# Token tiles normalised on chip, class products in column groups and keys by quarters in an eight-core transformer kernel

## The chip, the cores and the metric

One Trainium2 chip, 8 NeuronCores, in two dies of four. Every core runs the same program on 4 of the 32 images and, for the class token's last product, on its own 128 columns. The metric is the device time of the slowest core in microseconds, median of the runs.

## What is computed

Cut to what matters, per image (128 tokens and one class token, width 1024):

```python
h = tok(log_dt, Lambda, x, 1024)               # [32, 128, 1024], a sum over 64 complex exponentials per token
h = concat([cls_tok, h], axis=1)               # 129 rows per image
n = layernorm(h)
q, k, v = n @ wq.T, n @ wk.T, n @ wv.T         # 32 query heads, 8 key and value heads of 32
attn = softmax(causal(rope(q) @ rope(k).T / sqrt(32)))
h = h + (attn @ v) @ wo.T
h = h + layernorm(h) @ sum(alphas * bases).T   # 4 bit planes of 1024 x 1024 with row factors
```

With 129 keys the mask by best chunks of the reference allows all causal keys: the first 128 positions are always allowed, and so are the last 128.

## The kernel before, in words

The work is written out by hand for the five engines (TensorE is PE, VectorE DVE, ScalarE ACT, GpSimd POOL, SyncE SP); each walks its own list in order and waits on semaphores. There are two stages.

`prelude` makes the tokens and the weights of the last product. The tokens come in 16 steps of 8 tokens x 4 images. In step i POOL and DVE write the factors (L416, L417, L676 to L680), PE multiplies them into PSUM (L718), ACT evicts them (L493) into one of three buffers, the last step into `last_tokens`, and SP stores them to `x_tok` in DRAM (L336). Rows come back from there as tiles of 32 tokens x 4 images with a row per token, 128 x 1024 (`load_rows`, L92). There are four such quarters. The class token's row and the first two quarters are normalised by ACT inside the step loop (L507 to L524, with the power on POOL, L404, at the steps that START, SQUARE, NORM and RSTD say), turned by PE (L737, after the steps in TURN_AFTER) and split into high and low parts in fp32r by ACT (L487) and DVE (L663): `th`, `tl` for tokens, `ch`, `cl` for the class token. Between the steps PE also makes the weights of the last product (L698), and SP stores them to `wf`. A weight panel is 1024 x 256 in fp32; panel 0 holds values, 1 keys, 2 to 5 queries, 6 to 9 the output projection, 10 to 13 the last product. A panel is loaded into one of two stage buffers, and its high part (ACT) and low part (DVE or POOL) are written to `w0`, `w1`, `wh2`, `wh3` and so on; the buffer is free for the next panel but one when the low part is made (L1006).

`transformer` follows the list that `schedule` writes (L758), which each engine walks for its own part. Its head, L772 to L774: statistics and norms of quarters 2 and 3 (`ns`, `n`), the class token's key and value products (`ck`, `cv`, three fp32r products per block of 128, the class column broadcast to 128 weight columns, L1359), their turns (`ckt`, `cvt`, L1364), the keys in two halves of 256 token columns for each of two head blocks (`kp` and `k`, `key_part`, L1325), the turns of quarters 2 and 3 (`x`, L1352), the splits of panels 2 to 4 (`split`, `low`), four query products (`q`, 512 moving columns) and the first value products (`v`). A product is `three`, L1314: for each of 8 blocks high x high, high x low, low x high, 24 matmuls. The rest is attention in 8 units (scores L1412, exponentials L1139, turns L1423, probabilities by values L1440), with the other query and value products, the output projection and the last product in between.

The last 32 rows of quarter 3 are the last token step. They go to DRAM and back (L1003) before DVE can take the statistics of quarter 3 (L1169).

## Time and profile before

| what | us |
|---|---|
| median of 2 runs | 320.04 (318.99 and 321.08) |
| the profiled execution | 319.46 |
| its slowest core, core 1, first to last instruction | 317.7 |
| the other cores | 310.7 to 315.9 |
| PE busy on core 1 | 265.5 |
| DVE, ACT, POOL busy | 206.8, 163.8, 154.0 |

Times in rows are microseconds from the first instruction of the core. A row of the timeline is start, length, engine, line, operation, output and inputs with their shapes, and in brackets how long the engine had been idle before it and what ended that. PEld are the weight loads of PE, which run beside its products. An fp32 product stands in the trace as two passes, each with its load; an fp32r product as one.

### The profile page before, as it was taken

What the parts mean: (1) busy time and instruction counts of PE and PEld (TensorE: products, weight loads), DVE (VectorE), ACT (ScalarE), POOL (GpSimd) and SP (SyncE); (2) the same over time, 40 slices, a digit from 0 to 9 for tenths busy, and PEclk for the clock granted to TensorE, in tenths of its full rate; (3) what the DMA queues carried; (4) which work ended last, traced back from release to release, by engine and by line L of the source; (5) the groups of instructions that cost most, each with busy time, mean ns of one, the idle gap of its engine ahead of it and who ended that gap; (6) DMA issues with size and microseconds to landing.
All of it is one profiled execution on the core that took longest, in us unless ns stands there. A gap on an engine that the chain in (4) does not pass through costs nothing.

```text
span 317.7 us, 7669 instructions; the slowest of 8 cores (310.7 to 317.7 us)
## 1 busy us (share of the span) xinstructions
PE 265.5 (84%) x3084; PEld 239.0 (75%) x3084; DVE 206.8 (65%) x373; ACT 163.8 (52%) x446; POOL 154.0 (48%) x127
## 2 busy tenths in 40 slices
PE   0086437876699999999999599999999989999996
PEld 0086437765599988997877288877887879999996
DVE  1999978799846554277869966896897654421111
ACT  2899805488515030057868658877987624200000
POOL 3568999899910565822596762100010437660000
PEclk9998757999599999999999879999999999999999
DMA  6938999666483682303034123000000030511111
GB/s 203 352 76 315 337 268 316 199 203 136 118 228 105 164 264 103 134 0 129 21 118 134 55 78 135 2 2 0 3 3 0 2 132 2 182 38 50 35 50 52
DMA packets 17203, 37.66 MB, mean 119 GB/s; under 512 B 9840, under 2 KB 12432, under 8 KB 13840
## 3 DMA queue, kind: packets, MB, share of 16 engines
q1 hardware_dynamic: 15872, 28.76, 30.3%
q0 software_dynamic: 1152, 8.39, 7.6%
q8 instruction: 25, 0.41, 0.6%
q10 hardware_dynamic: 144, 0.02, 0.1%
q14 instruction: 10, 0.08, 0.1%
HBM read 24.57 MB, written 8.40 MB: 104 GB/s over the span
## 4 chain that ended last, share of the span: by engine, by line
PE 67%; DVE 9%; POOL 8%; issue 5%; ACT 5%; DMA 5%; SPq 0%; ACTq 0%; DVEq 0%; POOLq 0%
PE pI L1318 35%; PE pS L1318 16%; PE pT L1423 4%; PE pW L718 3%; PE pO L1440 2%; PE pS L1412 2%; DMA logdt<-in_log_dt 2%; PE pW L698 2%; POOL after_queries L1053 2%; POOL C L385 1%; ACT pr L1139 1%; DMA wfs<-x_tok 1%; DMA x_tok<-xk 1%; PE pI L1352 1%; POOL work L416 1%
## 5 line engine op out<-in xcount | busy, mean ns | idle before, releaser
L1139 ACT ACTIVATE pr<-pr,top 128x128 f32<-128x128 f32 x128 | 49.7, 394 | 23.5 <-DVE top L1264 23.5
L698 PE MATMUL pW<-pick,base 128*128 128x32 bf16 x768 | 20.8, 180 | 23.6 <-POOL pick L367 17.3
L1318 PE MATMUL pI<-w,th 128*128 128x256 f32 x208 | 39.2, 288 | 1.3 <-DVE x L1303 1.2
L698 PEld LDWEIGHTS pW<-pick,base 128*128 128x128 bf16 x768 | 20.2, 99 | 24.1 <-POOL pick L367 17.4
L1303 DVE TENSOR_TENSOR x<-pI,x 128x256 f32<-128x256 f32 x37 | 15.5, 420 | 32.5 <-PE pI L1318 32.5
L718 PE MATMUL pW<-work 128*64 128x64 f32 x512 | 22.4, 253 | 14.5 <-DVE work L680 8.1
L1318 PEld LDWEIGHTS pI<-w,th 128*128 128x128 f32 x208 | 32.3, 191 | 2.5 <-DVE x L1303 1.5
L718 PEld LDWEIGHTS pW<-work 128*64 128x64 f32 x512 | 20.5, 165 | 16.1 <-issue 11.8
L1091 POOL TENSOR_TENSOR rs<-rs,rope 128x512 f32<-128x512 f32 x9 | 15.5, 1723 | 30.5 <-DVE rs L1205 19.1
L1318 PE MATMUL pI<-w,tl 128*128 128x256 f32 x104 | 29.4, 282 | 0.0
L1151 ACT ACTIVATE pt<-pT 128x512 f32<-128x512 f32 x32 | 18.9, 590 | 20.0 <-PE pT L1423 16.2
L1318 PE MATMUL pI<-wh,th 128*128 128x256 f32 x96 | 29.1, 303 | 0.0
L1318 PE MATMUL pI<-wl,th 128*128 128x256 f32 x96 | 27.8, 289 | 0.0
L1318 PE MATMUL pI<-wh,tl 128*128 128x256 f32 x96 | 27.7, 289 | 0.0
L1080 POOL COPY last_tokens<-rec 128x512 f32<-128x512 f32 x8 | 6.8, 853 | 38.2 <-DVE rec L1272 38.2
L1139 ACT ACTIVATION_READ_ACCUMULATOR pr<-pr,top 128x1 f32 x128 | 24.6, 192 | 0.0
L1264 DVE TENSOR_REDUCE top<-pr 128x4 f32<-128x516 f32 x32 | 22.1, 691 | 1.1
L1260 DVE TENSOR_TENSOR pr<-pS,mask 128x512 f32<-128x512 f32 x32 | 21.5, 673 | 2.0 <-PE pS L1412 2.0
L1423 PE MATMUL pT<-ident,pr 128*128 128x128 f32 x128 | 20.1, 281 | 2.7 <-ACT pt L1151 2.6
L1318 PEld LDWEIGHTS pI<-wh,th 128*128 128x128 f32 x96 | 19.0, 198 | 4.2 <-issue 4.2
L1318 PE MATMUL pI<-th,w 128*128 128x512 f32 x64 | 20.8, 396 | 0.0
L1318 PEld LDWEIGHTS pI<-w,tl 128*128 128x128 f32 x104 | 19.9, 191 | 0.0
(245 smaller groups left out, 774.8 us busy)
## 6 DMA issues: line engine op xcount, KB each, us to landing
stage<-in_panels SPq DMA_DIRECT2D x10, 1024.0 KB, 6.3
base<-in_bases POOLq DMA_DIRECT2D x8, 1024.0 KB, 9.6
wf<-wfs SPq DMA_DIRECT2D x4, 1024.0 KB, 7.1
stage<-wf SPq DMA_DIRECT2D x4, 1024.0 KB, 5.0
x<-x_tok SPq DMA_DIRECT2D x4, 512.0 KB, 11.2
out_tokens<-x SPq DMA_DIRECT2D x16, 128.0 KB, 1.9
x_tok<-xk SPq DMA_DIRECT2D x10, 128.0 KB, 3.6
wfs<-x_tok SPq DMA_DIRECT2D x2, 512.0 KB, 4.2
```

The costliest lines, as they stand in the source:

```text
L698: last = nc.tensor.matmul(pW[n % 2 if n < LATE else 1][:, i, OB * b:OB * (b + 1)], base[n % NBASE][:, b, P * i:P * (i + 1)], pick[:, NPART ...
L718: last = nc.tensor.matmul(pK[i % 2][64 * r:64 * r + NB * NA, q * NBT:(q + 1) * NBT], G[u][:, h * NB * NA:(h + 1) * NB * NA], b[u][:, h * N ...
L1053: last = nc.gpsimd.tensor_tensor(wl[place_of(n)].rearrange("p i n -> p (i n)")[:, c], stage[n % 2][:, c], wh[place_of(n)].rearrange("p i n ...
L1080: nc.gpsimd.tensor_copy(recb.rearrange("p (m j d) -> p m j d", m=4, j=4), rec[u % 2][:].rearrange("p (j m) -> p m j", m=4).unsqueeze(3) .b ...
L1091: nc.gpsimd.tensor_tensor(both(rs[r % 2][:]), both(rs[r % 2][:]), sin, ALU.mult).then_inc(sin_done, 1)
L1139: last = nc.scalar.activation(v, v, ACT.Exp, scale=-1.0, bias=top[par][:, 4 * j + m:4 * j + m + 1], accum_out=sums[par][:, 4 * j + m:4 * j ...
L1151: nc.scalar.activation(pt[j][:], pT[:], ACT.Copy).then_inc(pt_copied, 1)
L1260: V_.tensor_tensor(v, four(pS[j]), mask[:].unsqueeze(1).broadcast_to([P, 4, T]), ALU.add).then_inc(masked, 1)
L1264: V_.tensor_reduce(tops(top[par], j), with_zero(pr[par], j), AX.X, ALU.min).then_inc(top_ready, 1)
L1303: V_.tensor_tensor(res, bank[:, 0:PW], res, ALU.add).then_inc(item_taken, 1)
L1318: last = nc.tensor.matmul(out, lhs(a, i), rhs(b, i), start=(i == blocks.start and k == 0), stop=(i == blocks.stop - 1 and k == 2))
L1423: last = nc.tensor.transpose(pT[:, m * T:(m + 1) * T], pr[u % 2][:, c:c + T], ident[:])
```

## The change

It has these parts:

- The last 32 rows aren't loaded from DRAM. Their statistics are taken where they lie, in `last_tokens` (128 partitions, which are 2 token parities x 4 images x 16 parts of a row, by 4 token pairs x 64). DVE sums (steps `("d", SUM)` and so on), PE adds the 16 parts of a row by a product with a block matrix (`blocks`, a new constant), DVE centres, ACT squares, DVE sums, PE adds, POOL takes the power, DVE scales, and PE turns them with eight fp32 products. Quarter 3 keeps 96 rows for the way over DRAM (LAST_ROWS).
- The class products `cv` and `ck` are 8 fp32 matmuls each, straight from the raw panel in its stage buffer and the class column `c32`, block i in column group i mod 4; a product with `share` (1/32) adds the groups and turns the result.
- The keys are made by quarters: eight runs of `key_part` with 128 columns instead of four with 256.
- Panels 2 and 3 are loaded into the probability buffers `pr`; panel 4 goes to stage 0 when the low part of panel 0 is made, which moves from POOL, at the end of the prelude, to DVE behind the second query product.
- In the prelude: the rows of quarters 0 and 1 get buffers of their own, ACT's norms of these two move by one step, so that the norm of quarter 1 stands behind the eviction of step 14; the low parts of quarter 1 stand on DVE ahead of the low part of the key panel; a store and a load of SP and a split of ACT move by some steps.

```diff
-    SQUARE, NORM, RSTD = 1, 2, 5
+    SQUARE, NORM, RSTD = 1, (2, 3, 3), 5
-    SPLIT_AFTER = (9, 5)
+    SPLIT_AFTER = (10, 5)
-    STORE_AFTER = {1: 2, 6: 3}
-    ROWS_AFTER = {4: 0, 9: 1, 12: 2}
+    STORE_AFTER = {1: 2, 9: 3}
+    ROWS_AFTER = {4: 0, 8: 1, 12: 2}
...
-        rows = [mem["xn"][0]] + [wfs[t % 2][:].rearrange("p i n -> p (i n)")[:, 0:D] for t in range(2)]
+        rows = [mem["xn"][0]] + [sb(f"rows{t}", [P, D]) for t in range(2)]
...
-            pool.wait_ge(mem["split_high"], 2)
-            pool.wait_ge(key_low, 1)
-            G_.tensor_tensor(mem["w0"][:, 1].rearrange("p i n -> p (i n)"), mem["stage"][0][:],
...
             for i in range(STEPS):
-                if i == LOW_AFTER:
-                    low_parts(0)
...
+            low_parts(1)
             dve.wait_ge(mem["split_high"], 1)
             V.tensor_tensor(mem["w1"][:, 1].rearrange("p i n -> p (i n)"), mem["stage"][1][:],
...
-            low_parts(1)
...
-    s = [("ns", 2), ("n", 2), ("ns", 3), ("ck",), ("kp", 0), ("n", 3)] + x(2) + [("kp", 1)] + x(3) + [("split", 2)]
-    s += [("cv",), ("ckt",), ("cvt",), ("low", 2), ("k", 0), ("split", 3), ("k", 1), ("q", 0), ("low", 3), ("q", 1)]
+    s = [("cv",), ("ck",), ("kp", 0, 0), ("d", SUM), ("kp", 0, 1), ("d", CENTRE), ("ns", 2), ("kp", 1, 0), ("d", SQUARES), ("kp", 1, 1)]
+    s += [("d", VARIANCE), ("n", 2), ("d", NORMAL), ("ns", 3)] + x(2) + [("kp", 2, 0), ("kp", 2, 1), ("n", 3), ("d", PARTS), ("split", 2)] + x(3)
+    s += [("low", 2), ("cvt",), ("ckt",), ("k", 0), ("split", 3), ("k", 1), ("q", 0), ("low", 3), ("q", 1), ("low", 0)]
...
+        stage_of = lambda n: pr[n - K_PANEL - 1][:, 0:IC * PW] if n in (K_PANEL + 1, K_PANEL + 2) else stage[n % 2][:]
...
-            load_rows(sp, mem, io, range(STEPS - 1, STEPS), xn[1], mem["rows_loaded"][1])
             for n in range(2, PANELS):
 
-                sp.wait_ge(split_low, n - 1)
+                if n == K_PANEL + 1:
+
+                    for k in range(2):
+                        sp.wait_ge(mem["wf_stored"][k], 32)
+                elif n == K_PANEL + 3:
+                    sp.wait_ge(value_low, 1)
+                    sp.wait_ge(class_ready, 1)
+                elif n == K_PANEL + 4:
+                    sp.wait_ge(mem["key_panel_low"], 1)
+                    sp.wait_ge(class_ready, 2)
+                elif n > K_PANEL + 4:
+                    sp.wait_ge(split_low, n - 3)
...
-            def key_part(block, quarters):
+            def key_part(block, quarter):
...
-                    last = three(bank[:, 0:KVW], lambda k, i: C[k][:, i, 0:1].broadcast_to([P, P]), lambda k, i: W[k][:, i, :])
...
                     for kb in range(2):
-                        last = nc.tensor.transpose(bank[:, P * kb:P * (kb + 1)], row[:, P * kb:P * (kb + 1)], ident[:])
+                        last = nc.tensor.matmul(bank[:, 2 * kb:2 * kb + 2], row[:, P * kb:P * (kb + 1)],
+                                                mem["share"][:].broadcast_to([P, 2]), start=True, stop=True)
+                    if kind == "cvt":
+                        last = nc.tensor.matmul(bank[:, KVW:2 * KVW], mem["share"][:].broadcast_to([P, P]), row[:],
+                                                start=True, stop=True)
...
                 elif kind == "kp":
+                    _, quarter, block = step
                     pe.wait_ge(mem["key_panel_low"], 1)
-                    pe.wait_ge(mem["early_low"], 6)
-                    key_part(step[1], KEY_PARTS[0])
+                    if quarter < 2:
+                        pe.wait_ge(mem["early_low"], 2 * quarter + 2)
+                        pe.wait_ge(mem["tokens_evicted"], STEPS)
+                    else:
+                        pe.wait_ge(item_taken, ITEM["x", 2, 1] + 1)
+                    key_part(block, quarter)
+                elif kind in ("cv", "ck"):
+                    raw = V_PANEL if kind == "cv" else K_PANEL
+                    bank = item_banks[6 + raw]
+                    pe.wait_ge(mem["class_column_ready"], 2)
+                    pe.wait_ge(panel_loaded[raw], 16)
+                    for i in range(IC):
+                        rows = slice(CW * (i % 4), CW * (i % 4) + CW)
+                        last = nc.tensor.matmul(bank[rows, 0:KVW], mem["c32"][:, i:i + 1].broadcast_to([P, CW]),
+                                                stage[raw][:, PW * i:PW * (i + 1)], start=(i < 4), stop=(i >= 4))
+                    last.then_inc(class_ready, 1)
+                elif step == ("d", SUM):
+                    pe.wait_ge(tokens_summed, 1)
+                    nc.tensor.matmul(pI[0][:, 0:4], mem["blocks"][:], total4, start=True, stop=True).then_inc(tokens_mean, 1)
...
```

How the change moves instructions is told by three pieces of the order in which they stand; the lines are those of each kernel.

PE before, from the turn of quarter 1 to the first query product; pI, pS are PSUM banks, th and tl the parts of the tokens, w1 the key panel, wh2 the first query panel:

```order
L737 MATMUL pW1<-ident,wfs1 128x128 [waits p_low_ready,p_rows_ready]
...
L1318 MATMUL pI1<-w1,ch 128x256 [waits p_low_ready,p_evicted,p_key_panel_low,const_loaded]
...
L1318 MATMUL pS2<-th,w1 128x4x64 [waits p_low_ready,p_key_panel_low]
...
L1352 MATMUL pS0<-ident,xn0 128x128 [waits xn_ready]
...
L1318 MATMUL pS3<-th,w1 128x4x64 [waits p_low_ready,p_key_panel_low]
...
L1352 MATMUL pI0<-ident,xn1 128x128 [waits xn_ready]
...
L1318 MATMUL pS0<-w0,ch 128x256 [waits split_low,item_taken]
...
L1364 MATMUL pS1<-ident,last_tokens 128x128 [waits item_taken]
...
L1364 MATMUL pI0<-ident,last_tokens 128x128 [waits item_taken]
...
L1318 MATMUL pS2<-th,w1 128x4x64 [waits p_key_panel_low]
...
L1318 MATMUL pI1<-th,wh2 128x512 [waits split_low,item_taken]
```

The rows of one product alternate between its high and low parts and are left out behind the first.

PE now, the same stretch; pT and pO are the two banks of attention's turns and values, rows1 the rows of quarter 1:

```order
L736 MATMUL pW1<-ident,rows1 128x128 [waits p_low_ready,p_rows_ready]
...
L1504 MATMUL pT<-stage0,c32 32x256 [waits panel_loaded0,p_high_ready,const_loaded]
...
L1405 MATMUL pS2<-th,w1 128x4x32 [waits p_evicted,p_low_ready,p_key_panel_low]
...
L1509 MATMUL pI0<-pt1,blocks 128x4 [waits tokens_summed]
...
L1519 MATMUL pI0<-ident,pt0 64x64 [waits tokens_normal]
...
L1442 MATMUL pI1<-ident,xn0 128x128 [waits xn_ready]
...
L1405 MATMUL pS2<-th,w1 128x4x32 [waits item_taken,p_key_panel_low]
...
L1442 MATMUL pS1<-ident,xn1 128x96 [waits xn_ready]
...
L1449 MATMUL pT<-share,pt2 128x2 [waits class_copied,share_ready]
...
L1405 MATMUL pS2<-th,w1 128x4x32 [waits tokens_low,item_taken,p_key_panel_low]
...
L1405 MATMUL pI1<-th,wh2 128x512 [waits split_low,item_taken]
```

The key runs are half as wide and twice as many, the class products stand ahead of all of them, and the products of quarter 2 follow directly on that quarter's turn.

DVE now, from the rotary of the first query product (L1268, L1269) to the first value; wl3, w0 and w1 take the low parts of panels 3, 0 and 4:

```order
L1268 TENSOR_TENSOR QT<-pI1,rope 128x512 [waits roped,item_ready]
L1269 STREAM_SHUFFLE rs0<-pI1 128x512
L1326 TENSOR_TENSOR wl3<-pr1,wh3 128x2048 [waits split_high]
L1268 TENSOR_TENSOR QT<-pS0,rope 128x512 [waits roped,item_ready]
L1269 STREAM_SHUFFLE rs1<-pS0 128x512
L1319 TENSOR_TENSOR w0<-stage0,w0 128x2048 [waits split_high]
L1268 TENSOR_TENSOR QT<-pS1,rope 128x512 [waits roped,item_ready]
L1269 STREAM_SHUFFLE rs0<-pS1 128x512
L1326 TENSOR_TENSOR w1<-stage0,w1 128x2048 [waits split_high]
L1268 TENSOR_TENSOR QT<-pI0,rope 128x512 [waits roped,item_ready]
L1269 STREAM_SHUFFLE rs1<-pI0 128x512
L1381 TENSOR_TENSOR V<-pI1,pt2 128x256 [waits item_taken,item_ready]
```

Before, the row of L1319 isn't there; the rest stands in the same order.

SP before, from the last token rows to the tiles x that the output projection adds to:

```order
L336 DMA x_tok<-last_tokens 128x4x64 [waits p_evicted]
L99 DMA xn1<-x_tok 96x1024 [waits tok_stored1,tok_stored2,tok_stored0,p_turned]
...
L99 DMA xn1<-x_tok 32x1024 [waits tok_stored2,tok_stored1,tok_stored0]
L1009 DMA stage0<-in_panels 128x2048 [waits split_low]
L1009 DMA stage1<-in_panels 128x2048 [waits split_low]
...
L1012 DMA x<-x_tok 128x1024 x4
```

Each panel waits for the low part of the panel two before it, and the last token step's 32 rows come ahead of all.

SP now, from panel 2 to panel 5:

```order
L1052 DMA pr0<-in_panels 128x2048 [waits p_wf_stored1,p_wf_stored0]
L1052 DMA pr1<-in_panels 128x2048
L1052 DMA stage0<-in_panels 128x2048 [waits class_ready,value_panel_low]
L1057 DMA x<-x_tok 128x1024 [waits tok_stored2,tok_stored1,tok_stored0]
L1057 DMA x<-x_tok 128x1024 x3
L1052 DMA stage1<-in_panels 128x2048 [waits class_ready,p_key_panel_low]
```

The rows' load is gone, panels 2 and 3 wait for nothing of the transformer, and panel 4 waits for the low part of panel 0 (value_panel_low).

## Rows read from the trace of the kernel before

**Rows 1.** The page: shares of the chain that ended last, by engine

```profile
PE 67%; DVE 9%; POOL 8%; issue 5%; ACT 5%; DMA 5%; SPq 0%; ACTq 0%; DVEq 0%; POOLq 0%
```

**Rows 2.** That chain in order of time, 78 to 136 us: start, length, what

```profile
80.44 2.71 POOL p_rstd L404
...
83.51 1.25 ACT wfs L524
...
84.81 1.97 PE pW L737 x8
86.78 3.29 PE pI L1318 x24
90.07 2.88 PE pS L1318 x24
92.95 0.87 PE pS L1352 x8
...
101.39 5.76 PE pS L1318 x48
107.15 5.47 PE pI L1318 x24
...
134.68 1.10 PE pS L1412 x32
```

**Rows 3.** Windows: busy time of each engine, then granted clock, DMA, GB/s

```profile
82.00:84.00 2.00, 0.63 (x12) 0.44 (x9) 2.00 (x4) 0.78 (x2) 2.00 (x2) 0.50 0.53 160
...
88.00:90.00 2.00, 2.00 (x20) 2.00 (x19) 0.95 (x2) 0.00 (x0) 0.43 (x1) 1.00 0.68 154
```

**Rows 4.** Timeline, 71 to 83 us: POOL's power, DVE's subtraction, PE's last token step

```profile
71.01 0.55 POOL L404 TENSOR_TENSOR p_rstd<-p_var,minus_half 128x1 f32<-128x1 f32 x1
...
80.46 2.28 DVE L682 TENSOR_TENSOR w<-stage,w 128x2048 fp32r<-128x2048 f32 x1
...
80.80 1.84 PE L718 MATMUL pW<-work 128*64 128x64 f32 x32 [0.89 <-ACT xk L493]
```

**Rows 5.** The same chain, 164 to 166 us: products with 32 weight columns

```profile
164.37 0.99 PE pO L1440 x8
165.36 0.84 PE pI L1386 x4
```

**Rows 6.** Timeline of PE: class turns, a token step, the class token's last product

```profile
67.38 0.68 PE L737 MATMUL pW<-ident,xn 32*128 32x32 f32 x8
68.01 1.15 PE L718 MATMUL pW<-work 128*64 128x64 f32 x32
...
281.62 0.29 PE L1318 MATMUL pS<-after_queries,ch 128*32 128x128 f32 x2
...
283.00 0.22 PE L1318 MATMUL pS<-after_queries,cl 128*32 128x128 f32 x1
```

**Rows 7.** PE's groups by shape: weights rows*columns, moving shape, count, busy us, mean ns

```profile
L1318 PEld LDWEIGHTS pS<-w,th 128*128 128x128 f32 x48 | 7.5, 192 | 0.0
L1318 PEld LDWEIGHTS pS<-after_queries,ch 128*32 128x32 f32 x16 | 1.4, 109 | 0.0
...
L737 PE MATMUL pW<-ident,xn 32*128 32x32 f32 x8 | 0.7, 225 | 0.0
```

**Rows 8.** Timeline, 96 to 99 us: quarter 3's turn and its two parts

```profile
96.53 1.03 PE L1352 MATMUL pI<-ident,xn 128*128 128x128 f32 x8
...
97.80 1.29 DVE L1251 TENSOR_TENSOR tl<-pI,th 128x512 fp32r<-128x512 f32 x2 [0.50 <-ACT th L1115]
```

**Rows 9.** Timeline, 101 to 126 us: low part of panel 2, split and low part of panel 4

```profile
101.73 2.28 DVE L1237 TENSOR_TENSOR wl<-stage,wh 128x2048 fp32r<-128x2048 f32 x1
...
110.52 1.92 ACT L1111 ACTIVATE w<-stage 128x2048 fp32r<-128x2048 f32 x1 [8.65 <-DMA stage<-in_panels]
...
123.53 0.69 DVE L1204 TENSOR_TENSOR QT<-pS,rope 128x512 f32<-128x512 f32 x1 [4.09 <-PE pS L1318]
...
124.15 0.73 DVE L1205 STREAM_SHUFFLE rs<-pS 128x512 f32<-128x512 f32 x1
124.78 2.27 DVE L1237 TENSOR_TENSOR w<-stage,w 128x2048 fp32r<-128x2048 f32 x1
```

More of the change, by code:

```diff
@@ L316, in _ @@
             store_weights(1)
-            for name in ("ident", "mask", "rope"):
+            for name in ("ident", "mask", "rope", "blocks"):
                 sp.dma_start(mem[name][:], io[name]).then_inc(mem["const_loaded"], 16)
@@ L518, in _ @@
                     nc.scalar.activation(var[r], squares[r], ACT.Identity, bias=signs[r, 10:11]).then_inc(var_ready, 1)
-                for t in after(i, NORM):
+                for t in (t for t, first in enumerate(START) if first + NORM[t] == i):
                     r = tile_rows(t)
@@ L748 @@
 FIRST_UNITS = 3
-KEY_PARTS = (slice(0, 2), slice(2, 4))
+SUM, CENTRE, SQUARES, VARIANCE, NORMAL, PARTS = range(6)
+LAST_ROWS = (QUARTER - 1) * HC * NB
 CLS = NB
@@ L844, in banks_of @@
                 continue
+            if step[0] in ("cvt", "ckt"):
+                bank[step], before[step] = (6 if step[0] == "cvt" else 7), None
+                continue
             turn = (turn + 1) % (2 if i in attention else 4)
@@ L970, in transformer @@
         panel_cols = lambda p: slice(PW * p, PW * (p + 1))
+        last_tokens = mem["last_tokens"][:, 0:HC // 2 * NBT]
+        centred, square = pt[0][:, 0:HC // 2 * NBT], pt[0][:, HC // 2 * NBT:HC * NBT]
+        total4, squares4, variance4, rstd4 = (pt[1][:, 4 * k:4 * k + 4] for k in range(4))
+        by_pair = lambda t: t.rearrange("p (q n) -> p q n", n=NBT)
+        to_pairs = lambda t: t.unsqueeze(2).broadcast_to([P, 4, NBT])
         four = lambda bank: bank[:].rearrange("p (i t) -> p i t", i=4)
+        x_rows = lambda step: LAST_ROWS if step[1] == 3 else P
         def parts_of(step):
@@ L982, in parts_of @@
             if kind == "x":
-                return [quarter_columns(t, blocks, step[1]) for t in (th, tl)]
+                return [quarter_columns(t, blocks, step[1])[:, :, :, 0:x_rows(step) // NB] for t in (th, tl)]
             return [t[:, blocks, tile_cols(step[1])] for t in (th, tl)]
@@ L992, in source_of @@
             if step[0] == "x":
-                return bank[:].rearrange("p (i h b) -> p i b h", i=4, b=NB)
+                return bank[:, 0:4 * x_rows(step)].rearrange("p (i h b) -> p i b h", i=4, b=NB)
             return four(bank)
@@ L1044, in _ @@
                                             ALU.pow).then_inc(rstd_ready, 1)
+                if step == ("low", K_PANEL + 2):
+                    pool.wait_ge(split_low, 2)
+                    for k in range(XK):
+                        pool.wait_ge(mem["tok_stored"][k], 16 * len(range(k, STEPS, XK)))
+                    pool.wait_ge(mem["rows_turned"], 6)
+                    for t in pr:
+                        nc.gpsimd.memset(t[:].rearrange("p (n k) -> p n k", k=TZ)[:, :, T:TZ], 0.0).then_inc(zeros_ready, 1)
                 if kind == "low" and step[1] not in VECTOR_SPLITS:
@@ L1286, in _ @@
                         else:
+                            V_.tensor_copy(vrow[:], bank[:, KVW:2 * KVW])
                             V_.tensor_copy(vcol[:], src).then_inc(item_taken, 1)
@@ L1323, in _ @@
             C = (ch, cl)
-            def key_part(block, quarters):
+            def key_part(block, quarter):
                 W = (wh[place_of(K_PANEL)], wl[place_of(K_PANEL)])
-                out = item_banks[BANK["k", block]][:].rearrange("p (b q h) -> p b q h", b=NB, q=4)[:, :, quarters, :]
-                rows = [t[:].rearrange("p i (b q h) -> p i b q h", b=NB, q=4)[:, :, :, quarters, :] for t in X]
+                out = item_banks[BANK["k", block]][:].rearrange("p (b q h) -> p b q h", b=NB, q=4)[:, :, quarter, :]
+                rows = [t[:].rearrange("p i (b q h) -> p i b q h", b=NB, q=4)[:, :, :, quarter, :] for t in X]
                 c = slice(P * block, P * block + P)
@@ L1346, in item @@
                     _, tile, half = step
+                    if step == ("x", 3, 1):
+                        pe.wait_ge(tokens_low, 1)
                     norm = ("n" if kind == "x" else "m", tile)
                     pe.wait_ge(xn_ready, NORMS[norm] + 1)
-                    rows = CW if kind == "y" and tile == CLS else P
+                    rows = CW if kind == "y" and tile == CLS else x_rows(step) if kind == "x" else P
                     for i in range(4):
@@ L1368, in item @@
                 elif kind == "k":
-                    last = key_part(step[1], KEY_PARTS[1])
+                    pe.wait_ge(item_taken, ITEM["x", 3, 1] + 1)
+                    pe.wait_ge(tokens_low, 1)
+                    last = key_part(step[1], 3)
                 elif kind == "q":
@@ L1450, in build @@
                "panel_loaded": [ctx.enter_context(nc.semaphore(f"panel_loaded{i}")) for i in range(2)]}
-        for name, shape in (("xc", [P, D]), ("ident", [P, P]), ("mask", [P, T]), ("rope", [P, 2 * T]), ("minus_half", [P, 1])):
+        for name, shape in (("xc", [P, D]), ("ident", [P, P]), ("mask", [P, T]), ("rope", [P, 2 * T]), ("minus_half", [P, 1]),
+                            ("share", [P, 1]), ("c32", [P, IC]), ("blocks", [P, P])):
             mem[name] = ctx.enter_context(nc.sbuf_tensor(name, shape, F32))
```

161 lines of the change are left out of this document (114 added, 47 removed).

## Prediction

> **What bounds the kernel now.** I read the share of the span by engine in the chain of waits first: 67% of it is TensorE (PE), 5% DMA [rows 1]. Then the chain in order of time over the stretch that the change rewrites [rows 2]. Up to 84.81 us it is GpSimd's (POOL) power, a normalisation on ScalarE (ACT) and, at 84.81, the turn of quarter 1, the prelude's third tile. From there to the scores of the first attention unit at 134.68 it is PE without a gap: class and key products, turns, query products, values. So in 84.81 to 134.68 what PE gets more or less to do moves the end one for one, and behind 134.68 the same chain runs on (still PE by two thirds), so I carry a shift there to the end undiminished. Last, the windows with the granted clock: it is 0.50 in 82 to 84 us and back at 1.00 only behind 88 [rows 3], that is 1.2 GHz instead of 2.4 behind a thin stretch; some 3 us of PE's work there run at half speed.
>
> I count from the first instruction of that turn to the first query product. Before: 84.81 to 107.0, 22.2 us: turn 1.6, two class products 3.5 and 2.9, class turns 0.9, four half key products at 2.87 (11.5), two turns at 0.87 (1.7).
>
> **A, the start.** PE is free at 82.64 (1.84 us from 80.80) and waits for rows that ACT normalises at 83.51, because POOL's power took 2.71 us beside VectorE's (DVE) 2.28 us subtraction of SBUF operands; the same power took 0.55 with no such neighbour [rows 2, 4]. Now DVE does the two low parts out of PSUM first, and ACT evicts step 14 ahead of its wait for the power instead of behind it. The power is then done at about 81.0, the rows at 82.5, and the turn starts as the last token step ends, at 82.65. Worth 2.15 us (0 if the power stays long).
>
> **B, class products.** Two runs of 24 become two runs of 8 fp32 products of 32 weight columns by 256, two after one another in each of four column groups. Nearest rows: the four probability products, also 32 weight columns in four groups, 512 wide, take 0.99 us together; two products of 256 in one group take 0.84 [rows 5]. Overlapping, eight take about 0.9; one after the other 3.4. I take 0.9, as the first row has their shape. The two stand where the clock is low: +0.9. Class turns become five fp32 products (eight passes of two columns, each with a 128-column load, and two of 256): about 1.4. B is 2.7 + 1.4 against 7.3: -3.2 us (upper bound +1.8).
>
> **C, keys by quarters.** This is the large term. Four runs of 24 products with 256 moving columns become eight runs of 24 with 128: 192 weight loads of 128 columns instead of 96. What does one take? A run of 256 columns has 0.12 us from start to start (2.87 / 24). If moving columns set this, half of them take half. The only fp32r products with 128 moving columns are the class token's last 24: 281.62 to 283.00 for 23 steps, 0.060 each, but they load 32 weight columns, not 128 [rows 6]. Loads: 109 ns for 32 columns and 192 for 128 in fp32r, 83 ns more for 96 columns, 0.86 ns per column [rows 7]. By that a 128-column load keeps its path busy for some 110 ns (estimate), as long as 256 columns move; at 256 the two hide each other, at 128 the load sticks out. That a load can set the pace shows in the eight class turns: only 32 moving columns, but 128 loaded, and 0.065 us each ((0.68 - 0.225) / 7) [rows 6, 7], more than the 0.060 of products that move four times as much behind a short load. So I take 0.119 per product, the pace of 256: 24 x 0.119 = 2.86 per quarter, eight quarters 22.9, C = +11.4 us. Lower bound 0.060: 1.44 per quarter, C = 0.
>
> The Trainium skill has two rules here. "TensorE: Matmul & The Clock Gate", section "LDWEIGHTS (loading the stationary operand)", puts a load at its columns over 1.2, 107 ns for 128 columns whatever moves; the trace's slope agrees, and by it alone C is 8 x 24 x 0.107 - 11.5 = +9.0. The section "Back-to-back issue gap" of the same page speaks against it: about 81 ns per product in a sustained stream of loads and products with 128 columns, which no run here shows; by it alone C is 8 x 24 x 0.081 - 11.5 = +4.1.
>
> **D, token statistics.** Two fp32 products with the block matrix, two passes each: four loads, 0.5 us. Eight fp32 64x64 products: sixteen passes at the pace of a token step, 32 in 1.15 us [rows 6]: 0.6. The last turn has 96 columns: -0.2. D = +0.9 (0.5 if all passes go at the pace of a token step, 2.2 if all twenty take 0.12). The SBUF hops between them (sum, centre, square, variance, scale) lie on DVE, ACT and POOL beside two to three microseconds of key products each, and cost nothing as long as those are long; the DMA round trip of the last 32 rows that they replace was hidden too, behind class products.
>
> **E, waits that were hidden.** Before, a half key product and a class product stood between a turn and its user. Now the keys of quarter 2 follow directly on that quarter's turn: from the start of a turn (96.53) to the end of its low parts (97.80 + 1.29) are 2.56 us [rows 8], 0.87 of it the turn: 1.7 us idle. The keys of quarter 3 follow on its turn behind the class turns only: another 0.2. E = +1.9 (between 0, if the parts are ready in the turn's own time, and 2 x 2.6).
>
> So turn to first query product takes 22.2 - 3.2 + 11.4 + 0.9 + 1.9 = 33.2, from 82.65 to 115.85, which is 8.9 us later than 107.0.
>
> **F, panel 4.** Query panels 2 and 3 go to the probability buffers early, but panel 4 goes to stage 0, which holds the value panel until DVE has taken its low part, and that now stands behind the second query product's rotary. SP's load waits for it, the x tiles behind it too; ACT's split waits for the load, DVE's low part of panel 4 for the split, and queued on DVE behind that is the rotary of query product 3, for which the second value product (its bank) and POOL's rope wait. With Q the start of the query products: second product done Q + 10.9; rotary 1.4; low part 2.3, done Q + 14.6; from the end of such a low part (101.73 + 2.28) to the split of the panel that it releases 6.5 (110.52) [rows 9], Q + 21.1; split 1.9, low part 2.3: Q + 25.4. Product 3 is done at Q + 21.8, so its rotary comes 3.5 us late, and the second value product starts at Q + 26.8 instead of Q + 24.7. Scores then start at Q + 29.7 against Q + 27.7 before: +2.0 us. Bounds: 0 if the load takes 2.1 less than in that row; +6 if it takes 4 more.
>
> **Sum.** 8.9 + 2.0 = +10.9 on the profiled execution's 319.46 (span 317.7 and 1.8 around it): 330.4. That execution stands 0.6 under the median of the two runs shown (320.04), so I leave it at 330.4.
>
> **Rivals.** First, not slower: moving columns set the pace, the load hides. For it: every longer run keeps its loads hidden, and 0.060 was seen with 128 columns; against it: the load slope and the class turns. C is 0: 330.4 - 11.4 = 319.0, no change. It decides from a pace of about 0.098 down (4.0 us fewer over 192 products), where the loss falls under 2%.
>
> Second, a pace between: the load is longer than the moving columns but is partly taken up by the two products of three that load the same weights. Halfway, at 0.090, C is 8 x 2.16 - 11.5 = +5.8 and the time 324.8, slower, but within 2%. Against it: at 256 columns the shared weights buy nothing, all steps are 0.12. (The pace of "Back-to-back issue gap" in the Trainium skill's "TensorE: Matmul & The Clock Gate" would give 323.1.)
>
> Third, faster by over 2%: the first rival, and with the gap at 82.6 gone the clock stays at 1.00 (up to 3 us of half-speed work at half price, -1.5) and panel 4 comes in time (-2.0), and the slowest core gains from the earlier rows more than core 1. 319.0 - 3.5 = 315.5; it needs 2 us more that I can't find.
>
> Fourth, slower still: column groups don't overlap for these products, because both passes of an fp32 product share a group: 2 x 2.5 = +5, 335.4. Against it: the probability products are fp32 as well.
>
> **Chances.** A measurement here tells about 2% (6.4 us) from no change. Forecast 0.62 (own range 327.5 to 332.5: paces 0.107 to 0.12, A and E each missed by a microsecond), first rival 0.18, second 0.10, third 0.04, fourth 0.06. Slower: 0.62 + 0.06; same: 0.18 + 0.10; faster 0.04. The range reaches down to the first rival's 319 and leaves out half of it, the third and the fourth, 0.19.
>
> **What would show it.** Rows of the key products with 128 columns: 0.119 us from start to start (right), 0.06 (wrong, first rival). Class products about 0.9 to 1.8 us per panel. PE starts the turn of quarter 1 without a wait for ACT's norm, near 82.6. A wait of PE of 1.7 us ahead of the keys of quarter 2, on DVE's low parts. DVE idle ahead of panel 4's low part, on ACT's split, and PE idle 2 us ahead of the second value product. The first scores near 145.5 instead of 134.68. Wrong it would be most of all if the eight quarters took under 19 us together.

## The result and the profile after

The changed kernel takes 340.07 us (median of 11 runs, 338.36 to 341.17) against 319.26 us before (10 runs): a ratio of 1.0636, 95% interval 1.0594 to 1.0677; ratios here leave out executions in which one die ran slower than the other at a lower granted clock. That is slower by 6.4%, in the direction of the forecast, but above its range (327.5 to 332.5) and above its slowest rival (335.4). The profiled execution took 338.79 us; its slowest core, core 0, spans 337.0 us, the others 322.8 (core 7) to 336.9.

The chain of waits is still TensorE (PE) by two thirds, as in [rows 1], with more of DVE. Shares by engine, from the profile's page of the changed kernel:

```profile
PE 65%; DVE 12%; POOL 9%; issue 6%; DMA 4%; ACT 4%; DVEq 0%; ACTq 0%; POOLq 0%
```

The chain in order of time over the rewritten stretch, core 0 of the changed kernel (start, length, what), which answers to [rows 2]:

```profile
83.59 1.06 PE pW L736 x8
84.65 1.00 PE pT L1504 x16
85.65 0.86 PE pO L1504 x16
86.52 2.83 PE pS L1405 x24
89.34 0.17 PE pI L1509 x2
89.51 5.41 PE pS L1405 x48
...
95.09 2.73 PE pS L1405 x24
97.83 0.62 PE pI L1519 x16
...
99.70 1.30 DVE tl L1340 x2
...
101.14 8.38 PE pS L1405 x48
...
111.51 1.06 PE pT L1452 x2
112.58 0.64 PE pO L1449 x4
113.22 10.34 PE pS L1405 x48
123.56 7.38 PE pI L1405 x24
...
139.97 6.36 DMA stage<-in_panels
...
155.03 1.10 PE pS L1533 x32
```

Read the rows with x48: each is two key runs, 48 products of the same shape. The first takes 5.41 us, the second 8.38, the third 10.34. The same work costs nearly twice as much from about 103 us on, and the first query product, 5.47 us in [rows 2], takes 7.38. The windows of that core show why (PE busy is the second number, the granted clock the one behind the five engines); they answer to [rows 3]:

```profile
98.00:101.00 3.00, 1.47 (x24) 1.17 (x20) 2.19 (x6) 1.93 (x4) 0.54 (x1) 1.00 0.01 3
101.00:104.00 3.00, 2.87 (x24) 2.90 (x24) 1.04 (x2) 1.23 (x1) 0.00 (x0) 0.91 0.03 5
104.00:107.00 3.00, 3.00 (x16) 3.00 (x15) 0.00 (x0) 0.00 (x0) 0.00 (x0) 0.50 0.00 0
...
122.00:125.00 3.00, 3.00 (x12) 2.71 (x12) 1.36 (x4) 0.00 (x0) 1.05 (x1) 0.50 0.00 0
125.00:128.00 3.00, 3.00 (x9) 2.32 (x9) 0.47 (x1) 0.00 (x0) 2.37 (x2) 0.61 0.02 5
128.00:131.00 3.00, 3.00 (x14) 2.44 (x13) 0.02 (x1) 0.00 (x0) 0.20 (x1) 1.00 0.00 0
```

The granted clock goes to 0.50 (1.2 of 2.4 GHz) behind the thin stretch at 98 to 101 us and comes back only inside the first query product, more than 20 us later, although PE is busy without a break from 104 us on. Cores 1 to 6 show the same: 0.50 behind that wait, and 1.00 again only inside the first query product. Core 7 of the same execution runs the same program with the same wait (1.66 us) and keeps 1.00. Its chain is the control:

```profile
99.72 5.55 PE pS L1405 x48
...
107.31 5.55 PE pS L1405 x48
112.85 5.51 PE pI L1405 x24
```

The difference is 2.83 us in the keys of quarter 2, 4.79 in those of quarter 3, 1.87 in the query product, and 1.7 in the turn of quarter 3 and the class turns between the two (3.70 from the end of one pair of key runs to the start of the next on core 0, 2.04 on core 7): 11.2 us.

The rest of the profile answers to [rows 4, 8, 9]. Timeline of core 0 of the changed kernel (start, length, engine, what, idle time before it):

```profile
81.33 0.58 POOL L403 TENSOR_TENSOR p_rstd<-p_var,minus_half 128x1 f32<-128x1 f32 x1
...
82.27 1.24 ACT L522 ACTIVATE rows<-rows,p_bias,p_rstd 128x1024 f32<-128x1024 f32 x1
...
83.56 1.09 PE L736 MATMUL pW<-ident,rows 128*128 128x128 f32 x8
...
101.14 0.30 PE L1405 MATMUL pS<-th,w 128*128 128x128 f32 x1 [1.66 <-DVE tl L1340]
...
146.35 1.92 ACT L1161 ACTIVATE w<-stage 128x2048 fp32r<-128x2048 f32 x1 [33.21 <-DMA stage<-in_panels]
```

POOL's power is short (0.58 against 2.71 in [rows 2]), the turn of quarter 1 stands right behind the last token step and takes 1.06 in the chain instead of 1.97, PE waits 1.66 us for the low parts ahead of the keys of quarter 2, and ACT's split of panel 4 has waited 33 us for its load, which is where [rows 9] had it wait 8.65. The class products, 1.00 and 0.86 in the chain, take what four probability products with 32 weight columns took in [rows 5].

### The profile page after: what moved, and what is told of

Same layout as the page of the kernel before. It is cut to its first block, busy times and chain, and to the rows that moved or that the text cites. A ratio compares the mean times of both kernels' runs of the same rounds, so it can differ in the third digit from the quotient of the medians.

```text
span 337.0 us, 7898 instructions; the slowest of 8 cores (322.8 to 337.0 us)
## 1 busy us (share of the span) xinstructions
PE 282.9 (84%) x3190; PEld 255.0 (76%) x3190; DVE 209.7 (62%) x377; ACT 164.5 (49%) x450; POOL 148.9 (44%) x128
## 4 chain that ended last, share of the span: by engine, by line
PE 65%; DVE 12%; POOL 9%; issue 6%; DMA 4%; ACT 4%; DVEq 0%; ACTq 0%; POOLq 0%
PE pI L1405 30%; PE pS L1405 18%; PE pT L1544 4%; PE pW L714 3%; PE pS L1533 2%; POOL work L415 2%; POOL work L416 2%; PE pO L1561 2%; DMA logdt<-in_log_dt 2%; DMA stage<-in_panels 2%; PE pW L694 2%; POOL after_queries L1103 1%; POOL C L384 1%; ACT pr L1200 1%; DVE work L676 1%
## 5 line engine op out<-in xcount | busy, mean ns | idle before, releaser
L1390 DVE TENSOR_TENSOR x<-pI,x 128x256 f32<-128x256 f32 x37 | 15.5, 420 | 31.5 <-PE pI L1405 31.5
L714 PE MATMUL pW<-work 128*64 128x64 f32 x512 | 22.1, 251 | 14.4 <-DVE work L676 8.8
L1405 PE MATMUL pS<-th,w 128*128 128x128 f32 x128 | 29.9, 332 | 1.7 <-DVE tl L1340 1.7
L1405 PEld LDWEIGHTS pS<-th,w 128*128 128x128 f32 x128 | 26.0, 248 | 2.3 <-issue 2.3
L1161 ACT ACTIVATE w<-stage 128x2048 fp32r<-128x2048 f32 x5 | 9.6, 1911 | 34.6 <-DMA stage<-in_panels 33.2
L1353 DVE TENSOR_REDUCE top<-pr 128x4 f32<-128x516 f32 x32 | 22.1, 691 | 1.1
```

Of the source, the lines that this page charges most:

```text
L714: last = nc.tensor.matmul(pK[i % 2][64 * r:64 * r + NB * NA, q * NBT:(q + 1) * NBT], G[u][:, h * NB * NA:(h + 1) * NB * NA], b[u][:, h * N ...
L1161: nc.scalar.activation(wh[place_of(n)].rearrange("p i n -> p (i n)"), stage_of(n), ACT.Copy).then_inc(split_high, 1)
L1353: V_.tensor_reduce(tops(top[par], j), with_zero(pr[par], j), AX.X, ALU.min).then_inc(top_ready, 1)
L1390: V_.tensor_tensor(res, bank[:, 0:PW], res, ALU.add).then_inc(item_taken, 1)
L1405: last = nc.tensor.matmul(out, lhs(a, i), rhs(b, i), start=(i == blocks.start and k == 0), stop=(i == blocks.stop - 1 and k == 2))
```

## Experiments

Theory 1: in this kernel the thin stretch ahead of the keys of quarter 2 lowers the granted clock, it stays low through the key runs of 128 moving columns behind it, and it comes back within runs of 256 or 512. Theory 2: the narrow products lower it by themselves, gap or no gap. Beside these stands what sets the full-clock pace of 0.114 us per product: the load, the moving columns or a fixed cost. Times are medians; the ratio is to the kernel before, run on the same chip beside it. Unless said otherwise an experiment starts from the changed kernel.

**e1_halves: part C alone undone.**

```diff
-    s = [("cv",), ("ck",), ("kp", 0, 0), ("d", SUM), ("kp", 0, 1), ("d", CENTRE), ("ns", 2), ("kp", 1, 0), ("d", SQUARES), ("kp", 1, 1)]
+    s = [("cv",), ("ck",), ("kp", 0), ("d", SUM), ("d", CENTRE), ("ns", 2), ("kp", 1), ("d", SQUARES)]
...
-                    last = key_part(step[1], 3)
+                    last = key_part(step[1], slice(2, 4))
...
-                    key_part(block, quarter)
+                    key_part(step[1], slice(0, 2))
```

> The change without part C: the keys again in four runs of 256 columns (quarters 0 and 1 behind the class products, quarters 2 and 3 behind the class turns). Theory 1 (a thin stretch lowers the granted clock, and products with 128 columns do not bring it back while products with 256 or 512 do): each run takes 2.9 us, the four about 11.6 against the 27 us that the eight took on the slowest core, and the clock, if it falls at the turns of quarters 2 and 3, is back within the key runs or at latest in the first query product. The narrower cover leaves some 2 to 3 us of new waits ahead of the turn of quarter 3: 322 to 326 us. Rival A (the clock falls by the gaps alone and comes back at its own time, whatever runs): only the full-clock part of C goes, 11.4 us: about 329 us, with the first query product still at 0.50. Rival B (the eight runs cost only what moving columns cost, the loss is elsewhere): over 335 us.

Measured 325.3 us, 1.0161 [1.0107, 1.0215]. Undoing part C gains 14.8 us, new waits included, more than its full-clock price: rival B is out, rival A (329) too. The clock still falls here, behind the now bare chain of token statistics (0.50 from 98 to 106 us on its slowest core), but it is back at 1.00 by 108 us, within the keys of quarters 2 and 3, which take 7.55 us for 48 products of 256 columns.

**e2_no_gap: the turn of quarter 2 ahead of the last key run of quarter 1.**

```diff
-    s = [("cv",), ("ck",), ("kp", 0, 0), ("d", SUM), ("kp", 0, 1), ("d", CENTRE), ("ns", 2), ("kp", 1, 0), ("d", SQUARES), ("kp", 1, 1)]
-    s += [("d", VARIANCE), ("n", 2), ("d", NORMAL), ("ns", 3)] + x(2) + [("kp", 2, 0), ("kp", 2, 1), ("n", 3), ("d", PARTS), ("split", 2)] + x(3)
+    s = [("cv",), ("ck",), ("kp", 0, 0), ("d", SUM), ("kp", 0, 1), ("d", CENTRE), ("ns", 2), ("kp", 1, 0), ("d", SQUARES), ("n", 2)]
+    s += [("d", VARIANCE)] + x(2) + [("kp", 1, 1), ("d", NORMAL), ("ns", 3), ("kp", 2, 0), ("kp", 2, 1), ("n", 3), ("d", PARTS), ("split", 2)] + x(3)
```

> Keys by quarters stay, but the turn of quarter 2 stands ahead of the last key run of quarter 1, so that its two parts are made beside that run and PE does not wait 1.7 us ahead of the keys of quarter 2. Theory 1 (the thin stretch of turn and wait lowers the clock): the granted clock stays 1.00 through the keys of quarter 2, 5.5 us instead of 8.4, and with the wait gone 4.5 us are saved there; behind the turn of quarter 3 and the class turns it may fall again: 327 us if it stays up to the query products, 334 to 336 if it falls there. Theory 2 (narrow products lower it by themselves, gap or no gap): the keys of quarter 2 still take 8 us or more and only the wait of 1.7 us is saved: 338 us.

Measured 326.24 us, 1.021 [1.0174, 1.0246]: 13.8 us less by an exchange in the order, with not one product fewer. The granted clock is 1.00 on all eight cores from 104 to 110 us. Theory 2 is out for products of 128 columns. The clock also stays up through the class turns. The chain of its slowest core, core 0, has the keys of quarters 2 and 3, the panel 4 load and the second value product at

```profile
97.78 5.51 PE pS L1405 x48
...
105.32 5.55 PE pS L1405 x48
110.87 5.53 PE pI L1405 x24
...
125.42 6.94 DMA stage<-in_panels
...
137.92 4.64 PE pI L1405 x24
```

The last row is the same mechanism once more: PE has waited 2.34 us for the late panel 4, the clock falls to 0.50 within the second value product (0.69 from 138 to 140 us, 0.50 from 140 to 142), and 24 products take 4.64 us. On core 1, where the load took 4.78 us, the same product takes 3.14 at 1.00.

**e3_low0_early: part F alone undone** (with a wait of the load for the split of panel 2).

```diff
-    s += [("low", 2), ("cvt",), ("ckt",), ("k", 0), ("split", 3), ("k", 1), ("q", 0), ("low", 3), ("q", 1), ("low", 0)]
+    s += [("d", VARIANCE), ("n", 2), ("d", NORMAL), ("ns", 3)] + x(2) + [("kp", 2, 0), ("kp", 2, 1), ("n", 3), ("d", PARTS), ("low", 0), ("split", 2)] + x(3)
+    s += [("low", 2), ("cvt",), ("ckt",), ("k", 0), ("split", 3), ("k", 1), ("q", 0), ("low", 3), ("q", 1)]
```

> Part F alone undone: DVE takes the low part of panel 0 ahead of quarter 3's parts instead of behind the second query product's rotary, so that stage 0 is free and panel 4 is loaded some 25 us earlier (its load now also waits for the split of panel 2). If the late panel costs what the prediction has for it, 2 us: 338.0 us, with the split of panel 4 and its low part done ahead of the rotary of the query product 3 and no wait of PE ahead of the second value product. Rival (the wait is hidden, as PE was late anyway at half clock): 340, no change.

Measured 337.58 us, 1.0547 [1.0483, 1.0611]. The intervals of the two kernels touch, so the trace decides. On its slowest core the first query product starts at 123.20 us and the scores at 152.47, 29.3 us later; in the changed kernel 31.5 (123.56, 155.03). The late panel cost 2.2 us on these two cores, 0.2 of it a slower query product. ACT's split of panel 4 now has its data in time and waits, by the row, for PE instead (its idle time is 10.52 us, ended by PE):

```profile
123.29 1.92 ACT L1163 ACTIVATE w<-stage 128x2048 fp32r<-128x2048 f32 x1 [10.52 <-PE pS L1407]
```

**e6_no_gap_low0: e2 and e3 together.**

> Experiment e2 (turn of quarter 2 ahead of the last key run of quarter 1) and experiment e3 (low part of panel 0 early) together: keys by quarters at the full clock, panel 4 in time. Theory 1: what is left against the kernel before is parts A to D alone. From e2's 326.2, less the wait of about 3 us ahead of the second value product and some 2 us at half clock behind it: 321 to 323 us. The prediction's sum without its terms E and F gives 326.5; by that, panel 4 costs nothing in e2. Rival (the late panel costs the 2.5 us that e3 showed, whatever the clock): 323.7 us.

Measured 324.84 us, 1.0148 [1.0099, 1.0196]; 1.4 us under e2 by the medians, 2.0 by the ratios. Both miss; the rival (323.7) is the nearer, and the intervals do not separate e6 from e2. The traces say more: from the first query product to the scores the slowest core takes 27.6 us in e6 and 31.7 in e2, but e2's core 1 takes 28.0. So with the keys at the full clock the late panel costs 0.4 us on the one core and 4.1 on the other, by how long its load takes (4.78 us on core 1, 6.94 on core 0) and whether the clock falls behind the wait; the prediction's F, 2.0, lies in the middle of that. Some 5 us are still lost against the kernel before with the clock up and panel 4 in time.

**e7_filler: work added into the wait.**

```diff
+                elif kind == "fill":
...
+                    for i in range(14):
+                        nc.tensor.matmul(spare, wh[place_of(K_PANEL)][:, i % IC, 0:P], seen[:, i % IC], start=(i == 0), stop=(i == 13))
...
+    s += [("d", VARIANCE), ("n", 2), ("d", NORMAL), ("ns", 3)] + x(2) + [("fill",), ("kp", 2, 0), ("kp", 2, 1), ("n", 3), ("d", PARTS), ("split", 2)] + x(3)
```

> The changed kernel with work added: between the turn of quarter 2 and its keys PE makes 14 products of 128 columns (1.6 us) whose result nobody reads, so that it is busy while DVE makes the low parts. Theory 1 (the idle 1.7 us lower the clock, and the narrow products behind it do not raise it): the granted clock stays 1.00 through both key runs, class turns and the first query product, and the time falls by some 10 us although work was added: 327 to 330 us. Theory 2 (narrow products or the turns themselves lower the clock): key runs at 0.21 us per product as before, 340 us.

Measured 328.25 us, 1.0265 [1.0217, 1.0313]: 11.8 us faster than the changed kernel with 14 products more. Timeline of PE, core 7 of this kernel:

```profile
95.75 0.60 PE L1442 MATMUL pS<-ident,xn 128*128 128x128 f32 x4
96.10 1.76 PE L1493 MATMUL pO<-th,w 128*128 128x128 f32 x14
98.01 0.30 PE L1405 MATMUL pS<-th,w 128*128 128x128 f32 x1 [0.15 <-DVE tl L1340]
```

PE stands where it stood, waiting for DVE's low parts, but it is not idle meanwhile: 0.15 us instead of 1.66. The granted clock is 1.00 on all eight cores from 104 to 110 us, where seven of eight had 0.50, and the chain has the full-clock lengths:

```profile
98.01 5.55 PE pS L1405 x48
105.60 5.55 PE pS L1405 x48
111.15 5.52 PE pI L1405 x24
```

The key products are all still there and still follow DVE's low parts; what was taken away is the idle time, so on those seven cores it is the idle time that costs the clock. Its other three executions agree: no core's mean granted clock is under 0.947 in any of the four, while in the changed kernel's profiled one the seven cores have 0.918 to 0.933 and core 7 0.958.

**e11_wide_filler: work added where the clock is already low.**

```diff
+    s += [("d", VARIANCE), ("n", 2), ("d", NORMAL), ("ns", 3)] + x(2) + [("kp", 2, 0), ("kp", 2, 1), ("fill",), ("n", 3), ("d", PARTS), ("split", 2)] + x(3)
...
+                    spare = item_banks[7][:, 0:256].rearrange("p (b q h) -> p b q h", b=NB, q=2)
+                    for i in range(24):
+                        nc.tensor.matmul(spare, wh[place_of(K_PANEL)][:, i % IC, 0:P], seen[:, i % IC], start=(i == 0), stop=(i == 23))
```

> The changed kernel with work added at the place where its clock is already low: 24 products of 256 columns behind the two key runs of quarter 2, whose result nobody reads. Theory 1 (wide products bring the granted clock back, narrow ones do not): the filler takes about 4.6 us, starts at 0.50 and ends at 1.00; the key runs of quarter 3 then take 5.5 instead of 10.3 us, class turns and first query product 2.6 less: about 337.5 us, faster than the changed kernel's 340 in spite of the added work. Rival (the clock comes back at its own time, some 23 us after it fell): 344 to 346 us.

Measured 335.48 us, 1.0508 [1.044, 1.0576]: 4.6 us faster than the changed kernel with 5.0 us of work added. The chain of its core 0:

```profile
100.25 8.15 PE pS L1405 x48
108.40 5.03 PE pO L1493 x24
...
115.44 5.54 PE pS L1405 x48
```

The 24 products of 256 columns take 5.03 us, between half speed and full speed, and behind them the key runs are at full speed. In the changed kernel the same run at that place took 10.34 behind 48 narrow products. Five of the eight cores had fallen to 0.50 here, and on all five the clock was back at the filler's end, some ten microseconds after it fell; on core 0 it was at 0.50 up to 112 us and at 1.00 from 114 on. The rival's 23 us are out. With e1 this bears out the other half of theory 1 in this kernel: behind products of 256 columns the clock was back, behind 128 it was not for more than 20 us.

**e8_short_loads: e2 with 48 products of 64 weight columns added.**

```diff
+                    for part in range(2):
+                        c = slice(64 * part, 64 * part + 64)
+                        three(spare, lambda k, i: W[k][:, i, c], lambda k, i: seen[k][:, i])
```

> Experiment e2 with 48 products added behind the second key run, with 64 weight columns instead of 128 and the same 128 moving columns; their result is not read. Load theory (the load of 128 columns sets the 0.115 us per product): 0.06 us each, which is what 128 moving columns took behind a 32-column load; 2.9 us together, 329 us. Rival (a fixed cost of an fp32r product of about 0.115 us, whatever its load): 5.5 us, 332 us.

Measured 328.98 us, 1.03 [1.0251, 1.0349], 2.7 us over e2. The chain of its slowest core, a usual key run of 24 and then the 48 added:

```profile
89.45 2.74 PE pS L1405 x24
92.19 2.89 PE pO L1405 x48
```

0.114 us per product with 128 weight columns, 0.060 with 64, at the same 128 moving columns. So at 128 weight columns the load sets the pace, and the fixed cost is out. With 64 the pace is that of 32 in [rows 6], so there the load no longer sets it.

**e9_move64: e2 with 64 moving columns per product.**

```diff
+                for part in range(2):
+                    b = slice(2 * part, 2 * part + 2)
+                    last = three(out[:, b], lambda k, i: W[k][:, i, c], lambda k, i: rows[k][:, i, b])
```

> Experiment e2 with each key run cut once more, to 64 moving columns (two images of four at a time): twice as many products, 48 per run, loads of 128 columns as before. Load theory: 0.11 to 0.115 us each as with 128 columns, 5.5 us a run instead of 2.8, eight runs 22 us more: 344 to 349 us. Rival (moving columns set the pace): 0.06 each and the time of e2, 326 us.

Measured 388.82 us, 1.2184 [1.2124, 1.2245], 40 us more than the load theory had, 63 more than the rival. The chain and the windows of core 4:

```profile
85.34 7.03 PE pS L1405 x48
...
92.75 20.53 PE pS L1405 x96
```

```profile
86.00:89.00 3.00, 3.00 (x30) 3.00 (x29) 0.00 (x0) 0.00 (x0) 0.00 (x0) 1.00 0.96 251
89.00:92.00 3.00, 3.00 (x17) 3.00 (x16) 0.00 (x0) 0.00 (x0) 0.00 (x0) 0.50 0.95 270
```

In the first window 30 products stand in 3 us, 0.1 us each as with 128 moving columns: the load theory holds. But then the clock falls to 0.50 with PE busy 3.00 of 3.00, without any wait of PE since 82 us, and stays there (0.214 us per product) until the first query product. All eight cores fall so, between 85 and 91 us. So theory 2, wrong for 128 moving columns, is right for 64 in this kernel: there the clock went with no gap ahead.

**e10_before_quarters: the kernel before with part C alone.**

```diff
-                return three(out, lambda k, i: W[k][:, i, c], lambda k, i: rows[k][:, i])
+                for q in range(2):
+                    last = three(out[:, :, q], lambda k, i: W[k][:, i, c], lambda k, i: rows[k][:, i, :, q])
+                return last
```

> The kernel before with part C alone: each of its four key runs of 256 columns cut into two of 128, nothing moved. Load theory at the full clock: eight runs of 24 at 0.115 us, 22.1 us instead of 11.5, +10.6 us: 330.5 us. Theory 1 adds: where the clock is at 0.50 when such a run begins it stays there, so 2.8 us more for each run that starts behind a thin stretch: up to 342 us if it stays low from 84 us on. Rival (moving columns set the pace): 320 us.

Measured 329.03 us, 1.0315 [1.026, 1.0369]. The keys stand behind a class product of 256 columns here and keep the full clock; the chain of its slowest core has them at

```profile
91.89 5.31 PE pS L1318 x48
...
98.10 5.31 PE pS L1318 x48
...
108.08 10.67 PE pS L1318 x96
```

together 21.3 us against 11.5 in [rows 2]: C is +9.8 us at the full clock here, 0.111 a product, and the time moved by 9.5. Moving columns as what sets the pace are out.

**e5_start_only: the kernel before with part A alone.**

```diff
-    SQUARE, NORM, RSTD = 1, 2, 5
+    SQUARE, NORM, RSTD = 1, (2, 3, 3), 5
...
+            low_parts(1)
             dve.wait_ge(mem["split_high"], 1)
...
-            low_parts(1)
```

> The kernel before with part A alone: ACT's norm of quarter 1 behind the eviction of step 14, and DVE's low parts of that quarter ahead of the low part of the key panel. If the start is worth what the prediction has for it, 2.15 us on the path: 0.993 of the kernel before, 317.7 us. If the full clock behind it is kept as well (no thin stretch at 82 to 84 us), up to 1.5 us more: 316 us. Rival (the power is long on some cores only, and the slowest core is another then): 319.8, no change.

Measured 317.99 us, 0.9939 [0.991, 0.9969]: 1.9 us less by the ratio. The power takes 0.55 on all eight cores; before, it was long (2.24 to 2.71) on three and 0.55 to 0.60 on five. The clock is still at 0.50 from 82 to 88 us on its slowest core, where PE now waits 1.55 us ahead of the last token step, so the further gain was not had.

**e4_wide_dense: keys by 256 columns, panel 0's low part early, the turns of quarters 2 and 3 side by side.**

```diff
+    s = [("cv",), ("ck",), ("d", SUM), ("kp", 0), ("d", CENTRE), ("ns", 2), ("d", SQUARES), ("kp", 1), ("d", VARIANCE), ("n", 2)]
+    s += [("d", NORMAL), ("ns", 3)] + [("d", PARTS), ("n", 3)] + x(2) + x(3) + [("split", 2)]
+    s += [("low", 2), ("cvt",), ("ckt",), ("low", 0), ("k", 0), ("split", 3), ("k", 1), ("q", 0), ("low", 3), ("q", 1)]
```

> The change with part C undone (keys in four runs of 256 columns), part F undone (low part of panel 0 ahead of the keys of quarters 2 and 3) and the turns of quarters 2 and 3 side by side, so that there is one thin stretch instead of two. Theory 1: starts 2 us earlier than the kernel before, 3 us less for the class products, 1 us more for the token statistics, waits of 1 to 3 us and one stretch of 3 to 4 us at half clock as before: 315 to 319 us, that is 1 to 5 us under the kernel before. Rival (the chain of sum, centre, squares, variance and norm, which keys by quarters covered, now stands bare on the path): 322 us or more, with waits of PE of 5 us and more ahead of the turn of the last token rows.

Measured 315.73 us, 0.9882 [0.984, 0.9924]: faster than both kernels, 4.0 us under the kernel before. Windows and chain of its slowest core, core 3:

```profile
95.00:98.00 3.00, 2.24 (x21) 1.95 (x19) 2.96 (x6) 2.34 (x5) 0.11 (x1) 1.00 0.44 178
98.00:101.00 3.00, 2.89 (x25) 2.84 (x25) 1.84 (x2) 3.00 (x2) 0.00 (x0) 1.00 0.00 0
```

```profile
98.24 5.99 PE pS L1407 x48
104.23 5.47 PE pI L1407 x24
```

The bare chain of token statistics costs PE 0.8 us at the turn of quarter 3 (busy 2.24 of 3.00), far from the rival's 5, and the granted clock stays at 1.00; the keys of quarters 2 and 3 take 5.99 for both blocks where the changed kernel's core 0 took 18.7, and the first query product starts at 104.23 instead of 123.56. Against e6, which differs from it in the width of the key runs and the order around them, it is 9.1 us faster; how the 9.1 divide between the two was not measured. One thin stretch of this size (0.76 us of idle time) did not cost the clock on that core.

## Why the prediction missed, point by point

| step | predicted, us | measured, us | from |
|---|---|---|---|
| A, start | -2.15 | -1.9 | e5 alone |
| B, class products and turns | 4.1 instead of 7.3 | 4.3 (3.1 at full clock) | chain: 1.00, 0.86, 2.40; core 7: 1.25 for the 2.40 |
| C at the full clock | +11.4 | +10.6, +9.8 | core 7's eight runs (22.1), e10's (21.3), less 11.5 |
| D, statistics on PE | +0.9 | 0.96 of work, less a shorter turn | 0.17, 0.17, 0.62 |
| E, wait ahead of quarter 2's keys | 1.7 | 1.66 | idle time in the timeline |
| F, late panel 4 | +2.0 | +2.2; +0.4 and +4.1 with the keys at full clock | e3; cores 1 and 0 of e2 against e6 |
| the clock behind that wait | nothing | +11.2 | core 0 against core 7; 11.8 by e7 |

The step that failed is C, where it took one price for all eight runs: "24 x 0.119 = 2.86 per quarter, eight quarters 22.9, C = +11.4 us". The pace was right for the first four runs (10.97 us in all, 0.114 a product) and its cause too: e8 shows the load of 128 columns. The other four ran mostly at half clock, 18.7 us. What the sum put at nothing is the clock behind E's wait: 11.2 us, of which 7.6 lie in those keys and 3.6 in the turns and the first query product. The eight runs took 29.7 us on core 0 and 22.1 on core 7; the prediction had looked for a miss only on the short side, under 19. The prediction had read the mechanism in [rows 3], a thin stretch and then 0.50, and it had found the new thin stretch itself, as E's wait; it priced that wait at its own length and let the products behind it run at full speed. The two belong together: in the kernel before, products of 256 columns stood behind the thin stretch and the clock was back by 88 us, so the loss was some 3 us of work at half speed; the change puts 128-column products behind its new one. The kernel of e7, where nothing is changed but that the wait is filled, takes 328.25 us: within the range, 2.2 under the forecast. So the other terms were right together to some 2 us, though C alone was 0.8 to 1.6 too high. Adding 11.2 to the forecast gives 341.6, 1.5 over the measured 340.07. F's size was partly luck: the wait came as described, but in e2 it cost 0.4 us on one core and 4.1 on another, where the clock behind the wait was again left out. One reading was loose too: the chain of [rows 2] is not PE without a gap, as 0.5 us from 100.41 on are DVE's; the sum does not use it.

Of the rivals, the first two (a pace of 0.06 or 0.09) fall with the 0.114 of the first four runs and the 0.111 of e10. The third had one thing right: with the gap at 82 us gone the clock stayed at 1.00 on core 0 up to the next gap. The fourth falls with the 0.86 to 1.00 us of the class products, eight in each: column groups overlap.

The Trainium skill, "TensorE: Matmul & The Clock Gate", section "Why this matters for your kernels", advises to keep TensorE busy, to get its clock up, and warns of idle gaps between bursts of matmuls, which lower it. That a gap does so the trace bears out (e7: with 1.66 us of idle time seven of eight cores fell, with 0.15 none); that being busy brings it back it does not, as PE was busy 3.00 of 3.00 us at 0.50 behind the gap, and there the measurement decides. The section "LDWEIGHTS (loading the stationary operand)" of the same page of the Trainium skill has a load at its columns over 1.2, an estimated 107 ns for 128. At the full clock the rows are near it (0.111 us per product in e10, 0.114 in the changed kernel); at 0.50 a product took 0.214 to 0.215 us, twice as long, and there too the measurement decides.

Not settled: why core 7 kept its clock through the same wait, as three cores did in e11's profiled execution. The turn and the wait have the same lengths on all eight cores (1.66 to 1.67 us of idle time), and no row was found that tells those cores from the others.

## What to carry to other kernels

Here a product could not go below its weight load (0.111 to 0.115 us for 128 columns at the full clock), so halving the moving columns from 256 to 128 halved nothing. A short wait on PE is to be priced with the clock behind it: look at what runs next, and if that is a long narrow run, put the wait elsewhere or fill it. Undoing the narrow runs was worth more here than the waits that this left bare (e1, e4).

## What was not expected

- 14 products whose result nobody reads made the kernel 11.8 us faster (e7), 24 wider ones 4.6 us (e11).
- A busy PE did not keep the clock: with 64 moving columns behind 128-column loads the granted clock went to 0.50 while PE was busy 3.00 of 3.00 us, and stayed there for over 80 us (e9).
- With 128 moving columns either level held: 1.00 for the whole of the key runs in e2, 0.50 for some 20 us in the changed kernel, at the same shape and PE as busy.
